# A mixture of experts with its tokens sorted by expert, in a four-layer kernel

**Trace summary.** One profiled execution on the slowest core, in us unless ns is written; L12 is line 12 of the kernel. 1 busy time (PEld: TensorE's weight loads), 2 busy tenths in 40 slices (PEclk: granted clock), 3 DMA queues, 4 the chain that ended last, 5 costly groups with the idle time before them and its releaser, 6 DMA issues. The chain is left out here.

```text
span 2921.1 us, 89731 instructions
## 1 busy us (share of the span) xinstructions
PE 2502.4 (86%) x33173; PEld 1792.5 (61%) x33175; DVE 2103.2 (72%) x4655; ACT 1702.6 (58%) x3063; POOL 428.9 (15%) x415
## 2 busy tenths in 40 slices
PE   3999988999999999799995547999999776999987
PEld 1666665766666666466674224666666564677765
DVE  7788877677666767677787886655555586777778
ACT  1666668878777878455553473444344463555542
POOL 1111110000000000111210222111111152111115
PEclk9999999999999999799998657999999896999988
DMA  5222210000000000122220002111111001222201
GB/s 202 73 73 63 63 51 22 2 2 1 2 2 2 2 2 2 33 76 69 74 68 23 0 0 63 46 50 48 52 49 44 2 0 42 66 74 74 63 27 54
DMA packets 85158, 121.36 MB, mean 42 GB/s; under 512 B 19248, under 2 KB 68400, under 8 KB 83888
## 3 DMA queue, kind: packets, MB, share of 16 engines
q1 hardware_dynamic: 84912, 117.74, 12.7%
HBM read 63.68 MB, written 52.95 MB: 40 GB/s over the span
## 5 line engine op out<-in xcount | busy, mean ns | idle before, releaser
L674 DVE TENSOR_REDUCE att_top<-bank 128x4 bf16<-128x480 f32 x768 | 468.7, 653 | 174.9 <-PE bank L438 170.1
L626 ACT ACTIVATE att_probs<-bank 120x512 f32<-120x512 f32 x768 | 429.2, 602 | 262.9 <-PE bank L466 142.1
L1119 DVE SCALAR_TENSOR_TENSOR moe_h_part<-moe_hid,moe_h_part 128x1024 f16<-128x1024 f32 x256 | 311.5, 1225 | 215.8 <-ACT moe_h_part L1035 215.2
L480 PE MATMUL bank<-att_probs,att_v_pad 120*32 120x128 f32 x8192 | 430.0, 279 | 0.0
L484 PE MATMUL bank<-att_probs,head_cols 120*32 120x128 f32 x8192 | 420.2, 273 | 0.0
L973 PEld LDWEIGHTS bank<-moe_w_part,moe_h_part 128*128 128x128 f16 x6144 | 356.3, 98 | 60.7 <-DVE moe_h_part L1119 29.6
L973 PE MATMUL bank<-moe_w_part,moe_h_part 128*128 128x128 f16 x6144 | 370.2, 219 | 26.2 <-DVE moe_h_part L1119 22.5
L962 PE MATMUL bank<-moe_x_part,moe_w_part 128*128 128x512 f16 x1536 | 361.5, 386 | 15.2 <-issue 13.3
L1026 ACT ACTIVATE moe_hid<-bank 128x512 f32<-128x512 f32 x512 | 296.3, 597 | 125.9 <-PE bank L962 120.0
L438 PEld LDWEIGHTS bank<-att_k_stack,att_q_block 96*128 96x128 f16 x4096 | 278.6, 99 | 138.2 <-issue 9.8
L438 PE MATMUL bank<-att_k_stack,att_q_block 96*128 96x120 f16 x4096 | 334.0, 220 | 7.0 <-DMA att_k_stack<-k_scratch 4.7
(11 more groups left out here) (225 smaller groups left out, 3559.5 us busy)
## 6 DMA issues: line engine op xcount, KB each, us to landing
q_scratch<-att_q_part SPq DMA_DIRECT2D x192, 128.0 KB, 2.1
att_q_block<-q_scratch SPq DMA_DIRECT2D x256, 96.0 KB
k_scratch<-att_k_part SPq DMA_DIRECT2D x192, 120.0 KB, 2.1
att_k_stack<-k_scratch SPq DMA_DIRECT2D x64, 360.0 KB, 3.3
x_res<-in_x SPq DMA_DIRECT2D x4, 1024.0 KB, 8.6
att_q_block<-att_topT SPq DMA_DIRECT2D x256, 4.0 KB, 1.8
out<-x_res SPq DMA_DIRECT2D x16, 256.0 KB, 2.0
ctxT<-in_ctx SPq DMA_DIRECT2D x2, 1920.0 KB, 22.5
```

The source lines that it names most:

```text
L480: t.matmul(o[32 * g:32 * g + 32, 0:P], v_pad[par][0:TK, b, g, j, :], p[0:TK, g, :], start=j == 0, stop=False)
L626: last = a.activation(o, i, ACT.Exp, scale=LIFT ** -2)
L674: v.tensor_reduce(o, S[s % 2][:, 0:GK].rearrange("p (g k) -> p g k", g=PART), AX.X, ALU.max).then_inc(maxed, 1)
L1119: return v.scalar_tensor_tensor(out=out, in0=full, scalar=lift, in1=hi, op0=ALU.mult, op1=ALU.subtract)
```

**Starting point.**

| what | value |
|---|---|
| median of three runs | 2914.48 us |
| the profiled execution's own time | 2922.86 us |
| its span | 2921.1 us |
| PE busy | 2502.4 us (86%) |
| PEld busy | 1792.5 us (61%) |
| DVE busy | 2103.2 us (72%) |
| ACT busy | 1702.6 us (58%) |
| POOL busy | 428.9 us (15%) |
| expert stage, first normalization starts | 439.0 us |
| expert stage, last matmul starts | 1202.6 us |
| 800 to 1000 us: PE, DVE, ACT busy | 187.87, 136.74, 156.86 us of 200 |
| 800 to 1000 us: granted TensorE clock | 0.98 |
| POOL between the two attention stages | idle for about 770 us |

**Computes.**

```python
def _L0_ffn_ref(x, choice, W1, W2):
    TOP_K = 2
    B, S, D = x.shape          # 64, 128, 128
    E = choice.shape[0]        # 8
    logits = jnp.einsum('bsd,ed->bse', x, choice)
    weights = jax.nn.softmax(logits, axis=-1)
    k_w, k_idx = jax.lax.top_k(weights, TOP_K)
    cw = jnp.sum(jax.nn.one_hot(k_idx, E, dtype=x.dtype) * k_w[..., None], axis=-2)
    xt = x.reshape(B * S, D)
    cwt = cw.reshape(B * S, E)
    y = jnp.zeros_like(xt)
    for e in range(E):
        h = jax.nn.silu(xt @ W1[e]) @ W2[e]     # 128 -> 512 -> 128
        y = y + cwt[:, e:e + 1] * h
    return y.reshape(B, S, D)
...
x = x + _L0_ffn_ref(_layernorm(x, axis=-1), L0_ffn_choice, L0_ffn_W1, L0_ffn_W2)
```

**Change tried.** The expert stage becomes three stages with a barrier behind each. The first norms all tokens, computes every token's two experts, counts the tokens of each expert, gives every token two places in a list sorted by expert (each expert's part is padded to whole tiles of 128), and writes the token's two fp16 halves to both places in a DRAM buffer, which is cleared first; 128 indirect transfers of 128 rows do this. The second stage reads the list in 34 quads of four tiles, 136 tiles in all, turns them, and runs each tile through one expert, whose number TensorE reads from SBUF into a register. The third fetches each token's two outputs with 128 indirect transfers and adds them to the residual. The weights of both layers are loaded and split in the first stage; the load of the first layer's weights during the setup stage is gone. In the diff tile and semaphore declarations and the removed stage are left out.

```diff
-def over_groups(eng, body):
+def over_groups(eng, body, n=NG):   # and n in place of NG in its body
...
-                sp.dma_start(C.w1[:], A["w1"]).then_inc(C.w1_in, 16)
...
+TILES = NB * 2 + E
+QUADS = TILES // 4
+SLOTS_ALL = TILES * P
+RING = 8
+def experts(nc, C, A):
+    with ExitStack() as stack:
+        def sb(name, shape, dt=F32):
+            return stack.enter_context(nc.sbuf_tensor(f"moe_{name}", shape, dt))
+        w1_part = sb("w1_part", [P, E, 2, FC, P], F16)
+        w2_part = sb("w2_part", [P, E, 2, FC, D], F16)
+        place = [sb(f"place{k}", [P, NB], I32) for k in range(2)]
+        weight = [sb(f"weight{k}", [P, NB]) for k in range(2)]
+        tile_expert = sb("tile_expert", [1, TILES], I32)
+        route_tokens(nc, C, A, w1_part, w2_part, place, weight, tile_expert)
+        run_experts(nc, C, w1_part, w2_part, tile_expert)
+        combine(nc, C, place, weight)
+def route_tokens(nc, C, A, w1_part, w2_part, place, weight, tile_expert):
+    with Phase(nc, "route") as ph:
...
+        xs = ph.sb("xs", [P, NB, 2, D], F16)
+        w_in = [ph.sb(f"w_in{i}", [P, FC, P]) for i in range(2)]
...
+        PREP, LOGITS, POS, COUNT = C.bank[0:2], C.bank[2], C.bank[3], C.bank[4:6]
...
+        def weights_of(k):
+            part, name = ((w1_part, "w1"), (w2_part, "w2"))[k // E]
+            return part[:, k % E, :, :, :], A[name][:, k % E, :, :]
+        with nc.Block() as block:
+            @block.sync
+            def _(sp):
+                sp.wait_ge(zero_ready, 1)
+                sp.dma_start(C.x_sorted[:, :].rearrange("(p r) d -> p r d", p=P),
+                             zeros[:].unsqueeze(1).to_broadcast([P, TILES, 2 * D])).then_inc(cleared, 16)
+                for k in range(2 * E):
+                    wait(sp, w_split, k - 1)
+                    wait(sp, w_loaded, 16 * k)
+                    sp.dma_start(w_in[k % 2][:], weights_of(k)[1]).then_inc(w_loaded, 16)
+            @block.tensor
+            def _(pe):
+                t = nc.tensor
+                def turn(n):
+                    pe.wait_ge(xn_ready, n + 1)
+                    wait(pe, xnT_ready, n - 1)
+                    for b in range(GB):
+                        last = t.transpose(PREP[n % 2][:, b * P:(b + 1) * P], xn[n % 2][:, b, :], C.ident[:])
+                    last.then_inc(xnT_psum, 1)
+                turn(0)
+                for n in range(NG):
+                    if n + 1 < NG:
+                        turn(n + 1)
+                    pe.wait_ge(xnT_ready, n + 1)
+                    for b in range(GB):
+                        last = t.matmul(LOGITS[:, (n * GB + b) * E:(n * GB + b + 1) * E], xnT[n % 2][:, b * P:(b + 1) * P],
+                                        C.w("choice"), start=True, stop=True)
+                    last.then_inc(logits_ready, 1)
+                pe.wait_ge(made, 1)
+                pe.wait_ge(chosen_ready, 1)
+                flat = chosen[:].rearrange("p b e -> p (b e)")
+                for e in range(E):
+                    last = t.matmul(COUNT[0][0:NB, e:e + 1], chosen[:, :, e], ones[:, 0:1], start=True, stop=True)
+                last.then_inc(counts_ready, 1)
+                t.matmul(POS[:, :], later[:], flat, start=True, stop=False)
+                pe.wait_ge(counted, 1)
+                t.matmul(COUNT[1][:, 0:E], ones[0:NB, :], count_b[:], start=True, stop=True).then_inc(counts_ready, 1)
+                pe.wait_ge(counted, 2)
+                t.matmul(POS[:, :], ones[0:NB, :], count_before[:].rearrange("p b e -> p (b e)"), start=False, stop=True)\
+                    .then_inc(placed, 1)
+            @block.scalar
+            def _(act):
+                a = nc.scalar
+                norm_root(nc, C, act, ns)
+                def high(n):
+                    act.wait_ge(xn_ready, n + 1)
+                    a.activation(xs[:, n * GB:(n + 1) * GB, 0, :], xn[n % 2][:], ACT.Copy, scale=X_LIFT).then_inc(x_hi, 1)
+                def transposed(n):
+                    act.wait_ge(xnT_psum, n + 1)
+                    wait(act, logits_ready, n - 1)
+                    a.activation(xnT[n % 2][:], PREP[n % 2][:, :], ACT.Copy).then_inc(xnT_ready, 1)
+                for n in range(NG):
+                    high(n)
+                    transposed(n)
+                act.wait_ge(less_most, 1)
+                a.activation(prob[:], prob[:], ACT.Exp).then_inc(exps, 1)
+                for k in range(2 * E):
+                    act.wait_ge(w_loaded, 16 * (k + 1))
+                    a.activation(weights_of(k)[0][:, 0, :, :], w_in[k % 2][:], ACT.Copy, scale=W_LIFT).then_inc(w_hi, 1)
+            @block.vector
+            def _(dve):
+                v = nc.vector
+                v.memset(zeros[:], 0.0).then_inc(zero_ready, 1)
+                norm_vector(nc, C, dve, ns)
+                def low(out, full, lift, hi):
+                    return v.scalar_tensor_tensor(out=out, in0=full, scalar=lift, in1=hi, op0=ALU.mult, op1=ALU.subtract)
+                def layer_norm(n):
+                    wait(dve, xnT_psum, n - 1)
+                    wait(dve, x_low, n - 1)
+                    normalized(nc, C, xn[n % 2], n).then_inc(xn_ready, 1)
+                layer_norm(0)
+                for n in range(NG):
+                    if n + 1 < NG:
+                        layer_norm(n + 1)
+                    dve.wait_ge(x_hi, n + 1)
+                    low(xs[:, n * GB:(n + 1) * GB, 1, :], xn[n % 2][:], X_LIFT, xs[:, n * GB:(n + 1) * GB, 0, :]).then_inc(x_low, 1)
+                ch = Chain(dve, step)
+                wide = [P, NB, E]
+                ch(v.memset(above[:], 0.0))
+                dve.wait_ge(logits_ready, NG)
+                lg = LOGITS[:, :].rearrange("p (b e) -> p b e", e=E)
+                ch(v.tensor_reduce(most[:], lg, AX.X, ALU.max))
+                v.tensor_tensor(prob[:], lg, most[:].unsqueeze(2).to_broadcast(wide), ALU.subtract).then_inc(less_most, 1)
+                dve.wait_ge(exps, 1)
+                ch(v.tensor_reduce(total[:], prob[:], AX.X, ALU.add))
+                ch(v.reciprocal(total[:], total[:]))
+                ch(v.tensor_tensor(prob[:], prob[:], total[:].unsqueeze(2).to_broadcast(wide), ALU.mult))
+                for e in range(E):
+                    if e + 1 < E:
+                        last = v.tensor_tensor(above[:, :, e, e + 1:], prob[:, :, e:e + 1].to_broadcast([P, NB, E - 1 - e]),
+                                               prob[:, :, e + 1:], ALU.is_ge)
+                    if e:
+                        last = v.tensor_tensor(above[:, :, e, 0:e], prob[:, :, e:e + 1].to_broadcast([P, NB, e]),
+                                               prob[:, :, 0:e], ALU.is_gt)
+                ch(last)
+                ch(v.tensor_reduce(rank[:], above[:].rearrange("p b f e -> p b e f"), AX.X, ALU.add))
+                v.tensor_scalar(chosen[:], rank[:], 1.5, None, ALU.is_lt).then_inc(chosen_ready, 1)
+                ch(v.scalar_tensor_tensor(out=prob[:], in0=rank[:], scalar=1.5, in1=prob[:], op0=ALU.is_lt, op1=ALU.mult))
+                dve.wait_ge(counts_ready, 1)
+                v.tensor_copy(count_b[:], COUNT[0][0:NB, 0:E]).then_inc(counted, 1)
+                dve.wait_ge(made, 1)
+                dve.wait_ge(counted, 1)
+                v.tensor_tensor(count_before[:], before_b[:].unsqueeze(2).to_broadcast([NB, NB, E]),
+                                count_b[:].unsqueeze(1).to_broadcast([NB, NB, E]), ALU.mult).then_inc(counted, 1)
+                dve.wait_ge(counts_ready, 2)
...
+                dve.wait_ge(placed, 1)
+                ch(v.tensor_tensor(slot[:], POS[:, :].rearrange("p (b e) -> p b e", e=E),
+                                   count[:].unsqueeze(1).to_broadcast(wide), ALU.add))
+                ch(v.tensor_tensor(slot[:], slot[:], chosen[:], ALU.mult))
+                ch(v.tensor_reduce(slot_a[:], slot[:], AX.X, ALU.max))
+                ch(v.tensor_reduce(slot_b[:], slot[:], AX.X, ALU.add))
+                ch(v.tensor_tensor(slot_b[:], slot_b[:], slot_a[:], ALU.subtract))
+                ch(v.tensor_copy(place[0][:], slot_a[:]))
+                v.tensor_copy(place[1][:], slot_b[:]).then_inc(places_ready, 1)
...
+                for k in range(2 * E):
+                    dve.wait_ge(w_hi, k + 1)
+                    part = weights_of(k)[0]
+                    low(part[:, 1, :, :], w_in[k % 2][:], W_LIFT, part[:, 0, :, :]).then_inc(w_split, 1)
+                dve.wait_ge(w_split, 2 * E)
+            @block.gpsimd
+            def _(pool):
+                g = nc.gpsimd
+                ch = Chain(pool, ph.sem("pool_step"))
...
+                pool.wait_ge(places_ready, 1)
+                pool.wait_ge(x_low, NG)
+                pool.wait_ge(cleared, 16)
+                for b in range(NB):
+                    for k in range(2):
+                        g.indirect_dma_start(C.x_sorted[:, :], bass.IndirectOffsetOnAxis(ap=place[k][:, b:b + 1], axis=0),
```

(187 more changed lines are left out.)

183 lines of the change are left out of this document (49 added, 134 removed).

**Estimate beforehand.** TensorE was taken as the bound where the change acts. Routing 65, scatter 160, experts 313, gather 160, barriers and ends 12 sum to 710 us against 765, so about 2860 us, range 2750 to 3010.

**After the run.** New time over old: 1.025, so slower.

The kernel became slower: 2986.92 us, the median of four runs (2985.57 to 2990.86), against 2914.96 us of before (four runs, 2912.97 to 2915.67). The ratio is 1.025, with a 95% interval of 1.0232 to 1.0268.

The account below looks back on a forecast made before the run.

Parts of the forecast that it names:

- The transfers: Scatter and gather, 128 indirect transfers each, issued by one engine and fully exposed: 1.25 us each, 160 us each way.
- barriers and ends: Term of the new expert stages' sum for their barriers and ends: 12 us.
- The routing: In front of the experts, hidden by nothing: normalizations and splits on VectorE 34 us, norm and wide steps about 30, together 65 us.
- the clear of 8.9 MB: Clearing the DRAM buffer before the scatter: should about fit under the routing.
- The chain inside a quad: Expert loop, open inside each quad: first layer, SiLUs and copies on ScalarE, low half, second layer, signals, together 7.2 us.
- The step that failed: Expert loop: reading four expert numbers into TensorE's registers and a lower clock add some 2 us, a guess, making 9.2 us.
- the forecast of the loop: Expert loop of 34 quads at 9.2 us each: 313 us in all.
- The lower clock: Expert loop on TensorE: a lower clock, guessed together with the four register reads at some 2 us a quad.
- The adverse case: Indirect transfers: software-written descriptors cost 1.8 us each rather than 1.25, adding 140 us, giving 3000 us; chance of slower 0.34.

**Why the prediction was wrong.**

It forecast 2860 us, faster by 55, and the kernel took 2987 us, slower by 72. Sorting cuts the block passes from 512 to 136, but what it saves is spent again.

**The main cause of the outcome.** The expert loop fell from nearly the whole 773 us stage to 430 us, which is some 343 us won. But three stretches now stand in line with it, in which it cannot run: 68 us of routing, 173 us of scatter and 168 us of gather, 409 us together, so the whole is 839 us. Of those, 340 us are indirect transfers, 128 each way at about 1.3 us on GpSimd, with TensorE empty. With half the transfers left out the kernel took 2832.5 us, 154 us less. And the loop is 1.7 times as long as it is without expert numbers from data: with constant numbers it was 257 us instead of 435 (both with lead-in) and the kernel 2804.5 us. Half of the transfers or the whole work on expert numbers, taken away alone, makes the kernel faster than the one before; together the costs make it slower.

**The transfers** were priced at 1.25 us each, 320 us both ways. They took 1.32 and 1.24 us in the rows, and the two stretches 340 us with barriers and ends. Right, though no row had priced one and 1.25 was picked below a bound of 2.1 us, so that it came this close is in part luck. The reasoning held: a transfer lands 2.2 to 2.5 us after the start of its issue, but the next is issued 1.26 us after the last. The Trainium skill, in "DMA: Bandwidth & Descriptors" (Anatomy of one DMA), puts the fixed time of a GpSimd transfer at about 2.0 us, dominated by completion latency and not by setup. This trace agrees with the total; of the 2.2 us it shows 0.96 us as GpSimd's own instruction and does not split the rest.

**The routing** was put at 65 us and took 68, and the clear of 8.9 MB was to fit under it: it landed in 32.9 us.

**The chain inside a quad** (four tiles of 128 tokens), 7.2 us from the first matmul through four SiLUs and copies to the last tile's second layer, was right: with constant expert numbers a quad took 7.1 us, and ScalarE worked through its eight operations in it without a pause.

**The step that failed** is the sentence that four expert numbers read into registers and a lower clock add some 2 us a quad, which gave 9.2 us. They added 5.2 us: 12.3 us a quad (7.1 and the difference of the two kernels), or some 106 us over 34 quads more than forecast. With 12 us of lead-in and end that the forecast of the loop did not have, and 11 us by which routing, scatter and gather (408 us) exceed their prices with barriers and ends (397 us), that makes the stage 839 us and not 710. Two parts of the 5.2 us were mis-sized: the prediction had no row for a load, and it left out what it costs to compute each weight address from a register. The parts, by kernels that were built one step apart:

| what | a quad |
|---|---|
| constants | 7.1 us |
| weight addresses computed from registers | +1.9 us |
| four loads spread through the quad | +1.6 us |
| the loads gathered at the head, with their bounds check | +1.7 us |
| the changed kernel | 12.3 us |

The last two terms, 3.3 us, are nearly all idle time. The changed kernel's TensorE idles for 116.8 us at the heads of its 34 quads, 3.4 us in each. With the numbers loaded once and only the addresses computed, that was 9.0 us. A load that was added at the head of a quad cost 0.71 us: loading each number twice made the stage 96.8 us longer for 136 loads, 88.5 us of it idle. The Trainium skill gives in "DMA: Bandwidth & Descriptors" (Latency and other measured facts) a floor of about 600 ns for a register load. Here the load instruction itself took 305 ns in the median, which is under that floor; with its bounds check and what no row shows it idled TensorE for 0.65 us.

**The lower clock**, which the prediction had in the same sentence, did come, but it is not what made the loop long. Idle time brings it down: a kernel with constants that was made to idle 3.5 us at the head of each quad had a granted clock of 0.78, as the changed kernel's 0.79, and its first 24 matmuls took 2.74 us instead of 1.50. With the loads spread in gaps of 0.4 to 0.6 us the clock stayed at 1.00. The Trainium skill, in "TensorE: Matmul & The Clock Gate" (Part 1: The HAM clock gate), says that an array that has idled falls back to 1.2 GHz, the lower of its two levels; these rows agree, with 114 ns for a matmul of 128 columns against 62. In the kernel with constants the lower clock cost 1.6 us a quad (54 us beyond the idle time). In the changed kernel it cost next to nothing: per instruction TensorE was busy for 86 ns at a clock of 0.79, 85 ns at 1.00 with the loads spread, and 83 ns at 1.00 with the numbers loaded once. Matmuls whose operand is addressed from a register were slow at the full clock already. Why the second layer's were slower there (90 ns) than in the changed kernel (76 ns) no run shows.

**The adverse case** that the prediction named, 1.8 us a transfer, did not come; the kernel became slower in another way.

What stays open: how much of the last 1.7 us is the bounds check, which left together with the placement. Its operations in the rows take about 0.17 us a load, 0.7 us a quad; by this estimate the other 1.0 us is the placement.

**What to carry to other kernels.**

When work is to be skipped by sorting, add up first what can no longer overlap: the sort, the scatter and the gather stand in line with the work, and at 1.3 us for 128 rows each the transfers alone here took 340 us, as much as the expert loop became shorter (343 us). Price a loop that takes its addresses from data at the engine that reads them: a register load in TensorE's own queue cost 0.7 us, and the second layer's matmuls, whose weights are addressed through registers, took 89 ns instead of 70. Spread such loads rather than gather them: four of them cost 1.6 us a quad when spread and without their check, and 3.3 us gathered with it. And when a clock is seen to fall, compare the busy time per instruction before giving it the blame: with constant addresses the lower clock cost 20 ns an instruction, with addresses from registers 1 to 3.

**What the runs showed of the hardware.**

The third attention stage, which no kernel here changes, was not of one length: 544.0 us before, 546.3 after, 540.4 with constants, 540.3 with each number loaded twice, 548.6 with half of the transfers and 543.2 with idle time in place of the loads, but 521.8 us with the loads moved ahead and 515.0 us with the numbers loaded once. The granted clock was 0.95 after and 0.97 in those two, and 0.96 with constants. In the form view of that stage TensorE waited 18.5 us in all for its transfers of 4 KB in the changed kernel (the first line) and 4.7 us with the loads moved ahead (the second):

```profile
L460 PE MATMUL bank<-neg_big,mask 128*120 128x512 bf16 x256 | 100.0, 391 | 18.5 <-DMA att_q_block<-att_topT 18.5
```

```profile
L460 PE MATMUL bank<-neg_big,mask 128*120 128x512 bf16 x256 | 97.8, 382 | 4.7 <-DMA att_q_block<-att_topT 4.7
```

Why is open. It means that two kernels that differ in the expert stage alone can differ by 25 to 31 us elsewhere, which is why the experiments were judged by the length of their own stage.
